# Last attention stage: x normalized by GpSimd instead of ScalarE, the transposed x copied by ScalarE instead of VectorE

### What does this kernel compute?

```python
def _L3_ffn_ref(hidden_states, Wq, bq, Wk, bk, Wv, bv, Wg1, bg1, Wg2, bg2, Wo, bo):
    ...
    pooled = hidden_states.mean(axis=1)
    logits = jax.nn.relu(pooled @ Wg1 + bg1) @ Wg2 + bg2
    vals, idx = jax.lax.top_k(logits, TOP_K)
    sm = jax.nn.softmax(vals, axis=-1)
    weights = jnp.zeros_like(logits).at[jnp.arange(B)[:, None], idx].set(sm)

    def moe_proj(W, b):
        Wc = jnp.einsum('be,ecd->bcd', weights, W)
        bc = weights @ b
        return jnp.einsum('btc,bcd->btd', hidden_states, Wc) + bc[:, None, :]
    q = moe_proj(Wq, bq).reshape(B, T, H, D)
    k = moe_proj(Wk, bk).reshape(B, T, H, D)
    v = moe_proj(Wv, bv).reshape(B, T, H, D)
    scores = jnp.einsum('bthd,bshd->bhts', q, k) / np.sqrt(D).astype(np.float32)
    attn = jax.nn.softmax(scores, axis=-1)
    out = jnp.einsum('bhts,bshd->bthd', attn, v).reshape(B, T, C)
    return out @ Wo + bo
...
x = x + _L3_ffn_ref(_layernorm(x, axis=-1), ...)
```

### What does the change do?

In the last stage alone, `xhat` is written by GpSimd's `tensor_scalar` (as it is in the first and second attention, which run the same function) instead of ScalarE's `activation`; in GpSimd's step it stands after `wide` and the bias. GpSimd's wait for ScalarE's `xhat_made` goes away, since the bias of a tile now follows its normalization on one engine. `xT` is written by ScalarE, after `oT`, instead of VectorE, where the copy stood between the maximum and the subtraction. VectorE's wait for `v_done` moves ahead of its `weights_both`.

```diff
--- before.py
+++ after.py
@@ -400,9 +400,6 @@
                     for u, s in at(i, r, 2):
                         wait(pool, mask_loaded[s], turns(u, s, 64))
                         wait(pool, s_done, u - 3)
-                if moe:
-                    for u, s in at(i, r, 1):
-                        wait(pool, xhat_made, u + 1)
                 for u, s in at(i, r, 3):
                     wait(pool, qk_kept, u + 1)
                     wait(pool, s_done, u - 3)
@@ -426,6 +423,11 @@
                 if out_bias is not None:
                     for u, s in at(i, r, 1):
                         pool.tensor_tensor(c.x[:, u, :], c.x[:, u, :], out_bias, ALU.add).then_inc(x_based, 1)
+                if moe:
+                    for u, s in at(i, r, 0):
+                        wait(pool, xT_done, u - 3)
+                        pool.tensor_scalar(xhat[:, s, :], c.x[:, u, :], c.rstd[:, bass.ds(u, 1)],
+                                           c.nmr[:, bass.ds(u, 1)], ALU.mult, ALU.add).then_inc(xhat_made, 1)
                 if split and i % 8 in (4, 5, 6) and i // 8 < EXPERTS:
                     e, q = i // 8, i % 8 - 4
                     piece = slice(q * PIECE, (q + 1) * PIECE)
@@ -600,11 +602,10 @@
                                        ).then_inc(oT_kept, 1)
                     else:
                         act.activation(oT[:, s, :], psO[:, ON:ON + P], ACT.Copy).then_inc(oT_kept, 1)
-                if not moe:
-                    for u, s in at(i, r, 1):
-                        wait(act, xT_done, u + 1)
-                        wait(act, qk_done, u - 3)
-                        act.activation(xT[:, s, :], psTY[:, 0:P], ACT.Copy).then_inc(xT_kept, 1)
+                for u, s in at(i, r, 1):
+                    wait(act, xT_done, u + 1)
+                    wait(act, v_done if moe else qk_done, u - 3)
+                    act.activation(xT[:, s, :], psTY[:, 0:P], ACT.Copy).then_inc(xT_kept, 1)
                 for u, s in at(i, r, 5):
 
                     wait(act, o_done, u - 1)
@@ -639,10 +640,6 @@
                     wait(act, pt1_done, u + 1)
                     act.activation(PT[:, s % 2, 4:8, :].rearrange("p g n -> p (g n)"), psPT[:, :], ACT.Exp
                                    ).then_inc(pt1_kept, 1)
-                for u, s in at(i, r, 0) if moe else ():
-                    wait(act, xT_done, u - 3)
-                    act.activation(xhat[:, s, :], c.x[:, u, :], ACT.Identity, bias=c.nmr[:, bass.ds(u, 1)],
-                                   scale=c.rstd[:, bass.ds(u, 1)]).then_inc(xhat_made, 1)
             run_steps(act, NT, DEPTH, RING, step)
 
         @block.vector
@@ -661,9 +658,6 @@
                         _, second_at = nc.values_load_multi_w_load_instructions(
                             moe["at"][0:1, 1, bass.ds(B2 * u, B2)], engines=(mybir.EngineType.DVE,),
                             min_val=0, max_val=3 * 3 * P, skip_runtime_bounds_check_because=IN_RANGE)
-                        wait(dve, xT_done, u + 1)
-                        wait(dve, v_done, u - 3)
-                        dve.tensor_copy(xT[:, s, :], psTY[:, 0:P]).then_inc(xT_kept, 1)
                 for u, s in at(i, r, 4):
                     wait(dve, max_made, u + 1)
                     wait(dve, pt1_done, u - 1)
@@ -675,6 +669,7 @@
                 if moe:
                     for u, s in at(i, r, 1):
                         wait(dve, wa_made, u + 1)
+                        wait(dve, v_done, u - 3)
                         for b in range(B2):
                             last = dve.scalar_tensor_tensor(
                                 out=Wc[:, s, b, :], in0=w_all[:, bass.ds(second_at[b], 3 * P)],
```

### What did one profiled run look like?

How to read it: one execution, slowest core, us unless ns; L and a number is a source line. 1 busy time by engine, 2 the same in 40 slices (tenths; PEclk the granted TensorE clock), 3 DMA queues, 4 the chain that set the end, 5 groups by cost and what they waited for, 6 DMA issues and landing times. The chain is left out here.

```text
span 2064.0 us, 79155 instructions
## 1 busy us (share of the span) xinstructions
PE 1838.5 (89%) x31023; PEld 1453.4 (70%) x31023; DVE 1629.3 (79%) x3786; ACT 1329.8 (64%) x3796; POOL 1135.3 (55%) x1424
## 2 busy tenths in 40 slices
PE   5999987989999979999989996899995762899998
PEld 4777754667888858888867773788884652777776
DVE  6888877876777768888856667677775997699998
ACT  4777775656666656665645554566663872699997
POOL 6777754876565525556558882763663243233332
PEclk9999997999999989999999998899997776799999
DMA  5222212001212139000001110135672520000000
GB/s 128 53 53 54 52 41 59 3 18 53 87 53 87 42 52 65 1 1 1 1 19 40 40 39 13 46 110 175 227 234 79 147 79 7 2 19 19 19 19 24
DMA packets 185351, 116.68 MB, mean 57 GB/s; under 512 B 82556, under 2 KB 177432, under 8 KB 181272
## 3 DMA queue, kind: packets, MB, share of 16 engines
q1 hardware_dynamic: 173656, 74.27, 15.6%
q0 software_dynamic: 8064, 35.97, 5.0%
q10 hardware_dynamic: 3264, 1.38, 0.3%
HBM read 83.28 MB, written 28.27 MB: 54 GB/s over the span
## 5 line engine op out<-in xcount | busy, mean ns | idle before, releaser
L1555 POOL TENSOR_TENSOR L1f_hl<-L1f_h,L1f_hh 128x512 fp32r<-128x512 f32 x128 | 167.3, 1308 | 125.6 <-DVE L1f_hh L1567 125.6
L1514 ACT ACTIVATE L1f_h<-L1f_H,L1f_w_b 128x512 f32<-128x512 f32 x192 | 132.5, 690 | 100.9 <-PE L1f_H L967 95.7
L409 POOL TENSOR_TENSOR L3f_wide<-L3f_flat,head_of_row 128x512 f32<-128x512 f32 x64 | 66.8, 1043 | 189.3 <-PE L3f_S L498 166.8
L1567 DVE CAST L1f_hh<-L1f_h 128x512 fp32r<-128x512 f32 x192 | 125.4, 660 | 33.8 <-ACT L1f_h L1514 31.6
L1940 DVE TENSOR_TENSOR L2f_both_h<-L2f_both_G,L2f_both_act 128x512 f32<-128x512 f32 x114 | 78.7, 690 | 78.4 <-ACT L2f_both_act L1915 77.7
L1915 ACT ACTIVATE L2f_both_act<-L2f_both_A 128x512 f32<-128x512 f32 x114 | 68.2, 598 | 107.0 <-PE L2f_both_G L967 107.0
L409 POOL TENSOR_TENSOR L1a_wide<-L1a_flat,head_of_row 128x512 f32<-128x512 f32 x64 | 66.7, 1042 | 114.0 <-ACT L1a_flat L633 114.0
L657 DVE TENSOR_REDUCE L1a_mx<-L1a_S 128x16 f32<-128x1024 f32 x64 | 78.4, 1225 | 63.9 <-PE L1a_S L498 63.9
L1832 POOL DMA_INDIRECT token_y<-L1f_w_w,L2f_both_token x88 | 90.0, 1022 | 53.1 <-DVE L1f_w_w L1959 32.1
L657 DVE TENSOR_REDUCE L0a_mx<-L0a_S 128x16 f32<-128x1024 f32 x64 | 78.3, 1223 | 31.3 <-PE L0a_S L498 31.1
L905 DVE COPY_PREDICATED L2a_weights<-L2a_mask_raw,L2a_S 128x1024 f32<-128x1024 int32 x64 | 86.5, 1351 | 18.8 <-PE L2a_S L822 18.8
(11 more groups left out here) (560 smaller groups left out, 6850.3 us busy)
## 6 DMA issues: line engine op xcount, KB each, us to landing
L0a_mask_raw<-mask SPq DMA_DIRECT2D x256, 32.0 KB, 1.9
expert_split<-L1a_split_halves SPq DMA_DIRECT2D x7, 1152.0 KB, 5.4
L2f_both_xhat<-sorted_x SPq DMA_DIRECT2D x22, 258.0 KB, 3.1
sorted_x<-L1f_zero SPq DMA_DIRECT2D x4, 1408.0 KB, 23.4
L0a_ctxT<-ctx_T SPq DMA_DIRECT2D x64, 64.0 KB, 1.9
L1a_ctxT<-ctx_T SPq DMA_DIRECT2D x64, 64.0 KB, 1.9
L1a_mask_raw<-mask SPq DMA_DIRECT2D x256, 0.1 KB
L2a_ctxT<-ctx_T SPq DMA_DIRECT2D x64, 64.0 KB, 2.3
```

The costliest lines, as they stand in the source:

```text
L409: pool.tensor_tensor(wide[:, s], flat[:, s, :].rearrange("p (b n) -> p b n", b=B2).unsqueeze(2).broadcast_to([P, B2, 4, S]), c.head_of_row ...
L1514: act.activation(h[:, q % 3, :], psH[:, q % 2, :], ACT.Relu, bias=b1[:, q:q + 1]).then_inc(h_kept, 1)
L1555: pool.tensor_tensor(hl[:, q % 3, :], h[:, q % 3, :], hh[:, q % 3, :], ALU.subtract).then_inc(hl_pool, 1)
L1567: dve.tensor_copy(hh[:, q % 3, :], h[:, q % 3, :]).then_inc(hh_made, 1)
```

### How long did it take before?

| what | value |
|---|---|
| median of three runs | 2061.81 us |
| profiled execution, its own time | 2065.76 us |
| its span in the trace | 2064.0 us |
| TensorE (PE) busy | 1838.5 us, 89% |
| VectorE (DVE) busy | 1629.3 us, 79% |
| ScalarE (ACT) busy | 1329.8 us, 64% |
| GpSimd (POOL) busy | 1135.3 us, 55% |
| xhat by ScalarE in the last stage | 64 instructions, sum 31.0 us |
| xT by VectorE in the last stage | 64 instructions, sum 18.0 us |

### What happened to the run time?

Run time went up by 0.93%.

The changed kernel takes 2082.44 us (median of 10 runs, 2078.42 to 2086.67), the kernel before 2061.94 us beside it (10 runs). The ratio is 1.0093, interval 1.0077 to 1.0109: slower by about 20 us, where 10 us less had been forecast.

The account below looks back on a forecast made before the run. The prediction took ScalarE as the bound, VectorE and TensorE close behind. All three were to sink by 0.15 to 0.2 us a step; 0.15 us times 66 steps is 10 us, giving 2052 us, range 2045 to 2061.

Parts of the forecast that it names:

- GpSimd also loses the wait for ScalarE's xhat: Last stage, GpSimd: with that wait gone, xhat is ready about a step early and TensorE gets back 0.2 us.
- way to the slower side: Last stage: late exponential and slowed VectorE SBUF reads make a step up to 0.05 us longer, 2065 us; chance of slower 0.07.
- TensorE gets back its 0.2 us: Last stage, weight load for the transpose: of its 0.64 us wait for xhat, about 0.2 us is truly lost and returns.
- ScalarE never waits, I take it as the bound: Last stage: ScalarE, busy 49.4 of each 50 us, sets the step; its step falls by some 0.18 us.
- VectorE loses 0.2 us of its step: Last stage, VectorE: without the 281 ns copy of xT its step falls about 0.2 us, as operations overlap by 0.1 us.

### Why was the prediction wrong?

**The main cause.** The change took away a wait that had kept GpSimd and VectorE apart. GpSimd's `wide` (the keys spread by heads, 1043 ns) used to start when ScalarE's xhat was done, together with VectorE's maximum, which reads PSUM. Without that wait it starts earlier, during VectorE's `weights_both` (the second expert's share added to a tile's weights, in two instructions), which reads two SBUF operands, and each holds the other up: `weights_both` rose from 619 to 820 ns a piece, 128 pieces, which is 26 us on VectorE. The removed copies gave back only about 5 us of its time (0.08 us a step, see below), and the balance of 21 us is close to the measured loss (2082.44 against 2061.94 us). The loop's step rose from 4.40 to 4.70 us. With `wide` alone started early in the kernel before, and no work moved, the time was 2103.99 us (ratio 1.0201), `weights_both` 1001 ns. With the whole change kept and `wide` held back until the scores of the tile before are done, it was 2058.11 us (ratio 0.9969), `weights_both` 618 ns. The early start is thus enough for the loss, and without it there is none.

**"GpSimd also loses the wait for ScalarE's xhat" was counted as a pure gain.** This is the step that failed. The prediction saw that GpSimd's work would come earlier, and asked only who would be served sooner, not what runs on VectorE at that time. Its way to the slower side did name GpSimd slowing VectorE's SBUF reads, but priced it at up to 0.05 us a step together with a late exponential. In the changed kernel `weights_both` lost 0.78 us in every second step (1.92 against 1.14 us for its pair), and TensorE's transpose waited for VectorE's sum into x, which ended 0.15 us before it in the slow step, as in the kernel before.

**"TensorE gets back its 0.2 us" was a misread wait.** The profile puts the idle time before the transpose down to ScalarE's xhat. That is the xhat of the same tile and it was late, but the transpose also waits for VectorE's sum into x, and the two ended together: at 1907.31 and 1907.36 us in one step, with the transpose at 1907.51. From the eleventh tile on the transpose started 0.14 to 0.15 us after the end of that sum in every step. An earlier xhat alone could thus give nothing. In the run with the whole change and `wide` held back, xhat was ready at 1902.92 us, 2.4 us ahead of its transpose at 1905.30, and the weight load's idle time was still 0.59 us, against 0.64 before.

**"ScalarE never waits, I take it as the bound" was wrong too.** The timeline of the kernel before:

```profile
1905.70 0.60 PE L448 MATMUL L3f_PT<-ident,L3f_less_max 128*128 128x128 f32 x4
...
1906.33 0.60 ACT L640 ACTIVATE L3f_probs_T<-L3f_PT 128x512 f32<-128x512 f32 x1
...
1907.08 0.28 DVE L697 TENSOR_TENSOR x_all<-L3f_TY,x_all 128x128 f32<-128x128 f32 x1
...
1907.40 1.22 DVE L657 TENSOR_REDUCE L3f_mx<-L3f_S 128x16 f32<-128x1024 f32 x1
...
1907.51 0.30 PE L507 MATMUL L3f_TY<-ident,L3f_xhat 128*128 128x128 f32 x1 [0.21 <-DVE x_all L697]
...
1908.54 0.28 DVE L666 COPY L3f_xT<-L3f_TY 128x128 f32<-128x128 f32 x1
1908.74 1.21 DVE L672 TENSOR_TENSOR L3f_less_max<-L3f_S,L3f_mx 128x1024 f32<-128x1024 f32 x1
```

ScalarE's second exponential starts at 1906.33, when the transposes into its PSUM tile end at 1906.30; the wait is hidden in the tail of the ScalarE instruction before it. On average this exponential started 0.61 us after the start of that instruction, and 0.52 us where the copy of xT had been added to ScalarE, so about 0.1 us a step was wait. The transpose at 1907.51 starts behind the sum into x, which ended at 1907.36. So TensorE and VectorE set the step together, each waiting for the other once in two steps. From the start of a transpose to the end of the next step's scores TensorE takes 4.21 us, the maximum starts 0.11 us later, from there to the end of the sum into x VectorE takes 4.30 us, and the transpose two after the first starts 0.15 us after that: 8.77 us for two steps, 4.38 each, as measured in the steady part of the loop. ScalarE had a little room: with the copy of xT moved to it from VectorE, and nothing else moved, the kernel took 2065.46 us (ratio 1.0014), 2 to 3 us more, where 0.2 us in each of 64 steps would have been 13.

**"VectorE loses 0.2 us of its step" was mis-sized.** The maximum (1907.40) is followed by the copy and then by the subtraction (1908.74), 1.34 us after it. Without the copy, the subtraction starts 1.24 to 1.26 us after the maximum on which it depends, not at once: the copy had filled most of that gap, and its removal is worth about 0.08 us a step. Since that round of two steps holds VectorE's pass once, the step shrinks by half of what the pass loses: with the whole change and `wide` held back that pass fell from 4.30 to 4.23 us and the steady step from 4.38 to 4.35.

**What held.** The lengths of the moved operations (xhat 488 ns on GpSimd, xT 278 ns on ScalarE) were near those taken from the other stages, and GpSimd had the time for them. The gain that the moves themselves bring, once the collision is away, is 5 to 6 us (2058.11 us, ratio 0.9969), and not 10; some 4 us of it lie in the first three steps of the loop, and why those are shorter was not tested.

### What carries over to other kernels?

A wait between engines can do a second job that its semaphore doesn't name: it sets when an engine's memory work falls against another's. Before a wait is removed, look in the timeline at what the freed engine will then start, and what VectorE runs at that moment; in this kernel GpSimd's SBUF work was free under VectorE's PSUM-reading operations, and one added wait was worth 1.2% (ratio to the kernel before 1.0093 without it, 0.9969 with it). And where the profile names a releaser, check by the tile counts that it is the one that the wait needs, and whether another one ended at nearly the same time: relief on one of two helps nothing.

### What did the runs show of the hardware?

- A VectorE instruction with two SBUF operands took 606 to 615 ns undisturbed and up to 1439 ns beside GpSimd's `wide`, which then kept its own length (1042 ns): more like a stop than a shared rate. The loser was the one that came second. With the order turned, `wide` took up to 1467 ns. The start of `wide` against that of the pair `weights_both` decided which: 0.40 to 0.51 us after it VectorE was stopped, from 0.57 us on GpSimd, and VectorE's second instruction starts at 0.53.
- The collision need not be steady: with both engines close, the loop fell into pairs of a slow and a fast step, so that a mean (820 ns) hid two values, about 610 and about 1400 (32 of 128).
- On VectorE an independent instruction started 1.14 us after the start of the maximum, a dependent one 1.24 to 1.26 us after. "VectorE: DVE Perf Modes" in the Trainium skill, section "The DRAIN you can't avoid", says of a row of eight copies that the semaphore costs nothing extra; here the one that waits on the instruction before it started about 0.1 us later, and the measurement decides.
